# Moving small steps of a fused convolution and Mamba block between the engines of a NeuronCore

## The chip, the core and the metric

One Trainium2 chip, one of its cores. The metric is the device time of one execution in microseconds. The kernel before takes 17902.42 us (median of 3 runs, 17888.45 to 17912.59).

## What is computed

The input x is 4 x 256 x 128 x 128, float32. Two layers follow each other, each with its residual:

```
x = x + involution_like(group_norm(x))            # layer 0: 9 taps, weights from a pooled map
x = x + vss_block(group_norm(x))                  # layer 1
# layer 1, tokens of 256 channels, cut into 4 chunks of 64:
xn  = layernorm(x) * g_norm + b_norm
ym  = mamba(xn chunk)       # in-projection, causal conv of 4, silu, softplus(dt), scan of 16 states,
                            # y = sum_n h_n*C_n + D*xc, times silu(z), out-projection
yn  = layernorm(ym); yn = gelu(yn @ fc1) @ fc2 + b2
ym  = yn + skip_scale * xn  # the mixing sum
y   = silu(batch_norm(ym @ W_out))
```

## The kernel before

A first stage makes the statistics and weights of layer 0, a second computes layer 0 and writes its result to a buffer in HBM (`x1_scratch`), laid out by unit. The third, the scan stage, is nine tenths of the time. It runs over 128 units of T = 512 pixels. The 256 channels of a pixel lie on 128 partitions in two halves j; each half carries two chunks c of 64 channels, each scanned over 128 inner channels and 16 states. So a unit has 2 x 2 x 16 = 64 rows q. For each row:

- ScalarE makes the decay exp(dt * a_n) (line 640),
- VectorE multiplies B's row by dt*x (`drive_q`, line 1103) and scans (`scan_q`, line 1112),
- GpSimd multiplies the state by C's row (`product`, line 423) and keeps the last column (line 417),
- TensorE adds the product to y in PSUM with an identity matmul (`total`, line 848).

B and C rows are broadcast from HBM to all partitions by SyncE, two rows at a time (`load_bc`, line 297). The load of B waits for VectorE's use of the old rows, the load of C for GpSimd's product; they stand on one queue, B ahead of C of the same pair. The buffer holds 8 rows of each.

Each engine has its own program, a loop over units written out by hand. A unit is 2 x 32 slots; slot s of half j handles row 32j+s, VectorE multiplies one row ahead, ScalarE is six rows ahead, TensorE four behind. Between the rows stand the steps of the neighbouring half units, at slots given by constants: F_ for the front (in-projection, conv, dt), B_ for the back (out-projection, second norm, MLP), U_ for what comes once a unit. Those that the change touches:

- The group norm of a token. `norm_centre` (VectorE, line 1065), `norm_rstd` (ScalarE), then `norm_scale` on VectorE at slots 12 and 30 (line 1072): xhat = xl * c_gn * rstd. ScalarE's `norm_out` (line 547) adds the bias and writes xn, two halves of which SyncE then copies to the other partitions (`shift`, line 322, behind the loads of rows 28 and 40). `skip_path` (line 621) makes xk = c_skip * xhat + c_kb.
- dt, by softplus: ScalarE relu and abs, exp (line 577, slot 12), GpSimd `relu_plus_e` (line 429, slots 12 and 13), ScalarE log (line 585), GpSimd `dt_rest` (line 437, slots 15, 16) and `dt_sum` (line 443, slots 18, 19). VectorE multiplies dt by x at the start of each 16 rows (`dt_x`, line 1079).
- The second norm. ScalarE's `y_rstd` (line 605, slot 13) leaves its factor in PSUM bank V; VectorE's `y_norm` (line 1083, slot 19) multiplies. fc1 on TensorE at slot 20 (its last quarter, line 822, at 23), GELU on ScalarE at 22, fc2 at 26 (line 828).
- `mix_in` (VectorE, line 1089, slot 28): xi = fc2's result in PSUM + xk. Then `w_out` on TensorE, `final` on ScalarE (line 628) into fin.
- The residual: SyncE loads it (`load_res`, line 303), GpSimd adds it to fin (`result`, line 449, slot 33), SyncE stores fin (`store_out`, line 308, behind the loads of rows 48 and 49).

Of the kernel before, what the change touches and what calls it, by code (L numbers as in the profile page):

```python
# [13 lines left out]
P = 128  # L14
# [22 lines left out]
F_Z, F_ZC, F_CONV, F_SILU, F_BC, F_BCC, F_DT, F_ABS, F_E, F_LN = 0, 1, 2, 7, 8, 9, 10, 11, 12, 13  # L37
F_X1, F_X2, F_DTS = 12, 15, 18
B_YZ, B_OUTP, B_YMC, B_YVAR, B_YRSTD, B_YN = LAG + 1, 9, 10, 11, 13, 19
B_FC1, B_GELU, B_FC1L, B_FC2, B_XI, B_XK = 20, 22, 23, 26, 28, 29  # L40
U_HAT, U_MEAN, U_CEN, U_SQ, U_VAR, U_RSTD, U_XG, U_XN = 3, 4, 5, 6, 7, 8, 12, 14
U_XG1, U_WOUT, U_FIN, U_RES = 30, 29, 31, 1
# [33 lines left out]
def build(nc, x, w_conv, gamma, beta, g_norm, b_norm, g_norm1, b_norm1, W_inT, W_cv, b_conv, W_xp, W_xpT, W_dtT,  # L76
          b_dt, A_log, D_par, W_outpT, skip, W_fc1T, b_fc1, W_fc2T, b_fc2, W_outT, bn_g, bn_b, bn_m, bn_v, out):
    with ExitStack() as ctx:
# [10 lines left out]
        AW = (2 * RING + 3 * DEEP + 6) * T  # L89
# [15 lines left out]
        xres = arena[:, o:o + 2 * T]  # L105
        gel = [arena[:, o + 2 * T:o + 4 * T], arena[:, o + 4 * T:o + 6 * T]]
        assert o + 6 * T <= AW

# [56 lines left out]
        c_kb = sb("c_kb", [P, NJ])  # L165
        xk = sb("xk", [P, NJ, T])
# [53 lines left out]
        u_wout, u_fin, u_res, u_xr, u_out = [sem(f"u_{n}") for n in ("wout", "fin", "res", "xres_loaded", "stored")]  # L220
# [21 lines left out]
        def _(sp):  # L242
# [58 lines left out]
            def load_res(u):  # L301
                sp.wait_ge(u_res, u + 1)
                sp.dma_start(xres.rearrange("p (a j t) -> p a j t", a=1, j=NJ),
                             x1s[bass.ds(u, 1)].rearrange("u p j t -> p u j t")).then_inc(u_xr, 16)

            def store_out(b, t, u):
                sp.wait_ge(u_res, u + 2)
                sp.dma_start(outv[bass.ds(b, 1), :, :, bass.ds(t * T, T)].rearrange("b p j t -> p b j t"),
                             fin[:, :, :].rearrange("p (a j) t -> p a j t", a=1)).then_inc(u_out, 16)
# [37 lines left out]
            def turn(b, t, v):  # L347
                load_res(v)
                for g in range(whole):
                    load_bc(v + 1, g)  # L350
                    beside(v + 1, g)
                    if g == late:
                        store_out(b, t, v)
# [14 lines left out]
            load_res(NU - 1)  # L368
# [4 lines left out]
        def _(pool):  # L373
# [28 lines left out]
            pool.sem_inc(u_res, 1)  # L402
# [42 lines left out]
            def result(u):  # L445
                pool.wait_ge(u_fin, u + 1)
                pool.wait_ge(u_xr, (u + 1) * 16)
                for j in range(NJ):
                    ins = pool.tensor_tensor(fin[:, j, :], xres[:, j * T:(j + 1) * T], fin[:, j, :], ALU.add)
                ins.then_inc(u_res, 1)  # L450

            def emit(u):
                if exists(u):
                    keep_flag(u)
                for j in range(2):
                    fu, fj = next_of(u, j)
                    for s in range(NQ):
                        if exists(u):
                            product(u, j * NQ + s)
                        for c in range(2):  # L460
                            if s == F_X1 + c and exists(fu):
                                relu_plus_e(fu, fj, c)
                            if s == F_X2 + c and exists(fu):
                                dt_rest(fu, fj, c)
                            if s == F_DTS + c and exists(fu):
                                dt_sum(fu, fj, c)
                        if j == 1 and s == U_RES and exists(u - 1):
                            result(u - 1)
# [10 lines left out]
        def _(act):  # L479
# [61 lines left out]
            def norm_out(u, j):  # L541
                if not (isinstance(u, int) and u == 0):
                    act.wait_ge(u_hist, 2 * (u - 1) + j + 1)
                act.wait_ge(u_xg, NJ * u + j + 1)
                for c in range(2):
                    rows = slice(c * DM, (c + 1) * DM)
                    ins = act.activation(xn[rows, j, c, 3:], xhat[rows, j, :], ACT.Identity, bias=c_bn[rows, j:j + 1])
                ins.then_inc(u_xn, 1)
# [51 lines left out]
            def y_rstd(u, j):  # L600
# [4 lines left out]
                act.activation(PS[:, V_BANK, :], ysq[:, :], ACT.Exp, scale=-0.5).then_inc(p_yrs, 1)  # L605
# [10 lines left out]

            def skip_path(u, j):
# [4 lines left out]
                               scale=c_skip).then_inc(p_xk, 1)  # L622
# [20 lines left out]
            def emit(u):  # L643
                for j in range(2):
                    fu, fj = next_of(u, j)
                    bu, bj = last_of(u, j)
                    for s in range(NQ):
# [8 lines left out]
                        if exists(bu):  # L656
                            for step, at in ((y_copy, B_YMC), (y_rstd, B_YRSTD), (gelus, B_GELU)):
                                if s == at:
                                    step(bu, bj)
# [10 lines left out]
                        if j == 0:  # L670
                            if s == U_XG1 and exists(u + 1):
                                history(u + 1, 1)
                            if s == U_XG1 + 1 and exists(u + 1):
# [13 lines left out]
        def _(pe):  # L687
# [136 lines left out]
            def fc2(u, j):  # L824
                pe.wait_ge(p_gel, 2 * u + j + 1)
                for h in range(2):
                    for c in range(2):
                        ins = pe.matmul(PS[c * DM:(c + 1) * DM, V_BANK, :], wfc2[:, h, :], gel[h][:, c * T:(c + 1) * T],
                                        start=(h == 0), stop=(h == 1))
# [60 lines left out]
        def _(dve):  # L890
# [89 lines left out]
            for j in range(NJ):  # L980
                link(dve.scalar_tensor_tensor(out=c_kb[:, j:j + 1], in0=c_bn[:, j:j + 1], scalar=c_skip, in1=c_b2,
                                              op0=ALU.mult, op1=ALU.add))
            dve.wait_ge(s_pp, 1)
# [85 lines left out]
            def norm_scale(u, j):  # L1069
                dve.wait_ge(u_rstd, u + 1)  # L1070
                wait(dve, p_xk, 2 * (u - 1) + j + 1)
                dve.scalar_tensor_tensor(out=xhat[:, j, :], in0=xl[:, j * T:(j + 1) * T], scalar=c_gn[:, j:j + 1],
                                         in1=rstd[:, :], op0=ALU.mult, op1=ALU.mult).then_inc(u_xg, 1)

# [5 lines left out]

            def y_norm(u, j):
                dve.wait_ge(p_yrs, 2 * u + j + 1)
                dve.tensor_tensor(yn[:, :], yn[:, :], PS[:, V_BANK, :], ALU.mult).then_inc(p_yn, 1)  # L1083

            def mix_in(u, j):
                s = 2 * u + j
                dve.wait_ge(p_f2, s + 1)
                dve.wait_ge(p_xk, s + 1)
                dve.tensor_tensor(xi[:, j, :], PS[:, V_BANK, :], xk[:, j, :], ALU.add).then_inc(p_xi, 1)
# [32 lines left out]
            def emit(u):  # L1122
                for j in range(2):
                    fu, fj = next_of(u, j)
                    bu, bj = last_of(u, j)
                    for s in range(NQ):
# [9 lines left out]
                        if j == 0 and exists(u + 1):  # L1136
                            if s == U_CEN:
                                norm_centre(u + 1)
                            if s == U_XG:
                                norm_scale(u + 1, 0)  # L1140
                            if s == U_XG1:
                                norm_scale(u + 1, 1)
                        if exists(bu):
                            if s == B_YN:
                                y_norm(bu, bj)
                            if s == B_XI:
                                mix_in(bu, bj)
# [3 lines left out]
            with dve.Fori(1, NU - 1) as u:  # L1151
                emit(u)
# [33 lines left out]
```

## Time and profile before

| | |
|---|---|
| median of 3 runs | 17902.42 us |
| the profiled execution, its own time | 17908.17 us |
| its span, first to last instruction | 17906.5 us |
| scan stage | from about 1700 us to the end |
| busy share of the span: VectorE, TensorE, GpSimd, ScalarE | 97, 82, 74, 68% |

A profile names engines PE (TensorE), DVE (VectorE), ACT (ScalarE), POOL (GpSimd), SP (SyncE). A row of the timeline view gives start and duration, and in brackets the idle time of the engine before it with what ended it. Durations of neighbours overlap a little, so the pace of a stream is read from one start to the next.

### The profile page before, as it was taken

How to read it: one execution, taken by the hardware profiler on the slowest of the kernel's cores; microseconds unless marked ns; L12 is line 12 of the kernel's file. 1: busy time of each engine (PE TensorE's matmuls, PEld its weight loads, DVE VectorE, ACT ScalarE, POOL GpSimd, SP SyncE). 2: the span in 40 equal slices, each digit the busy share in tenths (PEclk: the TensorE clock that was granted, in tenths of full speed). 3: DMA queues.
4: the chain of work that ended last, by engine and by line, in shares of the span. 5: the costliest groups of instructions: out<-in, count | busy, mean ns of one | idle time of the engine just before them, and what ended most of it. 6: DMA issues, size and time to landing. Idle time of an engine off the chain costs nothing.

```text
span 17906.5 us, 195737 instructions
## 1 busy us (share of the span) xinstructions
PE 14739.6 (82%) x32306; PEld 5493.1 (31%) x32306; DVE 17362.2 (97%) x19618; ACT 12098.0 (68%) x16084; POOL 13332.3 (74%) x14289
## 2 busy tenths in 40 slices
PE   1777888888888888888888888888888888888888
PEld 0332333333333333333333333333333333333332
DVE  8888999999999999999999999999999999999999
ACT  0112777777777777777777777777777777777776
POOL 0002888888888888888888888888888888888887
PEclk9898999999999999999999999999999999999998
DMA  4234888888888888888888888888888888888887
GB/s 172 111 112 147 285 284 285 283 285 288 282 286 283 283 283 282 285 283 287 283 286 282 289 282 286 282 281 283 283 283 283 284 281 287 284 287 279 287 280 264
DMA packets 1353746, 4807.93 MB, mean 269 GB/s; under 512 B 157016, under 2 KB 157536, under 8 KB 1337312
## 3 DMA queue, kind: packets, MB, share of 16 engines
q1 hardware_dynamic: 1336288, 4740.33, 77.5%
q0 software_dynamic: 17408, 67.11, 1.0%
q14 instruction: 40, 0.33, 0.0%
q8 instruction: 10, 0.16, 0.0%
HBM read 4571.69 MB, written 167.77 MB: 265 GB/s over the span
## 4 chain that ended last, share of the span: by engine, by line
DVE 32%; issue 29%; POOL 15%; ACT 10%; PE 9%; DMA 2%; DVEq 2%; SPq 0%; POOLq 0%; ACTq 0%
DVE arena L1112 17%; POOL arena L423 11%; PE PS L848 5%; DVE arena L1041 4%; DVE PS L1103 4%; ACT arena L640 3%; POOL rlu L429 2%; DMA arena<-bc_scratch 2%; PE PS L845 2%; DVE PS L1079 1%; ACT wlog L587 1%; POOL init L417 1%; ACT vab L585 1%; DVE xl L1065 1%; DVE bnst L915 1%
## 5 line engine op out<-in xcount | busy, mean ns | idle before, releaser
L423 POOL TENSOR_TENSOR arena<-arena 128x512 f32<-128x512 f32 x8192 | 10537.7, 1294 | 1028.1 <-DVE arena L1112 899.0
L1112 DVE TENSOR_TENSOR_SCAN arena<-arena,init,PS 128x512 f32<-128x512 f32 x8192 | 10423.3, 1272 | 2.9 <-ACT arena L640 0.5
L848 PE MATMUL PS<-arena,ident 128*128 128x512 f32 x16384 | 8431.8, 646 | 564.9 <-POOL arena L423 564.7
L640 ACT ACTIVATE arena<-dt,aneg 128x512 f32<-128x512 f32 x8192 | 5468.8, 712 | 1212.9 <-DVE arena L1112 1185.4
L1103 DVE TENSOR_TENSOR PS<-arena,PS 128x512 f32<-128x512 f32 x8192 | 5559.2, 679 | 178.5 <-DVE PS L1079 105.4
L848 PEld LDWEIGHTS PS<-arena,ident 128*128 128x128 f32 x16384 | 3203.9, 205 | 5659.9 <-issue 3590.6
L417 POOL TENSOR_TENSOR init<-arena,keepc 128x2 f32<-128x2 f32 x4096 | 844.6, 206 | 1255.4 <-DVE arena L1112 1253.4
L845 PE MATMUL PS<-xc,dgd 128*128 128x512 f32 x1024 | 849.4, 924 | 901.9 <-DVE yz L1120 901.9
L815 PE MATMUL PS<-yn,wfc 64*128 64x512 f32 x1536 | 806.7, 927 | 611.1 <-DVE yn L1083 611.1
L396 POOL DMA_DIRECT2D x_scratch<-arena x64 | 48.4, 756 | 1578.0 <-DVEq L1045 1543.8
L613 ACT ACTIVATE arena<-PS,cols 128x512 f32<-128x512 f32 x512 | 323.7, 683 | 1311.0 <-PE PS L822 1311.0
L733 PE MATMUL PS<-arena,dgw 128*128 128x512 f32 x2048 | 940.6, 620 | 314.1 <-DVE dgw L1027 170.0
L429 POOL TENSOR_TENSOR rlu<-rlu,vab 128x512 f32<-128x512 f32 x512 | 649.8, 1269 | 652.5 <-ACT vab L577 652.5
L774 PE MATMUL PS<-xn,wconv 128*128 128x512 f32 x2048 | 991.9, 606 | 162.9 <-ACT vab L556 162.9
L1041 DVE SCALAR_TENSOR_TENSOR arena<-arena,w 128x2048 f32<-128x2048 f32 x320 | 752.6, 2352 | 29.2 <-DVE arena L1034 16.6
L505 ACT ACTIVATE arena<-arena,coef 128x2304 f32<-128x2304 f32 (+1 forms) x64 | 145.9, 2280 | 854.7 <-DVEq L1044 854.3
L585 ACT ACTIVATE vab<-wlog 128x1024 f32<-128x1024 f32 x256 | 270.6, 1057 | 649.5 <-POOL rlu L429 649.5
L733 PEld LDWEIGHTS PS<-arena,dgw 128*128 128x128 f32 x2048 | 399.9, 198 | 854.1 <-issue 670.0
L845 PEld LDWEIGHTS PS<-xc,dgd 128*128 128x128 f32 x1024 | 205.2, 250 | 1471.9 <-DVE yz L1120 1471.4
L437 POOL TENSOR_TENSOR rlu<-rlu,wlog 128x512 f32<-128x512 f32 x512 | 650.4, 1270 | 2.4 <-ACT wlog L587 2.4
L443 POOL TENSOR_TENSOR dt<-vab,rlu 128x512 f32<-128x512 f32 x512 | 651.0, 1272 | 0.0
L774 PEld LDWEIGHTS PS<-xn,wconv 128*128 128x128 f32 x2048 | 378.2, 193 | 745.7 <-issue 723.5
(154 smaller groups left out, 13552.9 us busy)
## 6 DMA issues: line engine op xcount, KB each, us to landing
arena<-bc_scratch SPq DMA_DIRECT2D x8192, 512.0 KB, 4.9
xn<-xn SPq DMA_DIRECT2D x512, 128.5 KB, 4.3
arena<-in_x SPq DMA_DIRECT2D x64, 1024.0 KB, 4.5
x_scratch<-arena POOLq DMA_DIRECT2D x64, 1024.0 KB, 4.6
xl<-x_scratch SPq DMA_DIRECT2D x128, 512.0 KB, 7.8
arena<-x_scratch SPq DMA_DIRECT2D x128, 512.0 KB, 5.5
out_y<-fin SPq DMA_DIRECT2D x128, 512.0 KB, 5.9
arena<-in_x SPq DMA_DIRECT2D x48, 1152.0 KB, 4.9
```

The source lines that it names most:

```text
L417: pool.tensor_tensor(init[:, q - 1:q + 1], hst[:, r - 1:r + 1, T - 1:T].rearrange("p r a -> p (r a)"), keepc[:, :].to_broadcast([P, 2]), A ...
L423: pool.tensor_tensor(prod[:, r, :], hst[:, r, :], crep[:, q % RING, :], ALU.mult).then_inc(q_prod, 1)
L429: pool.tensor_tensor(rlu[:, t], rlu[:, t], vab[:, t], ALU.add).then_inc(p_x1, 1)
L640: act.activation(decay[:, q % DEEP, :], dt[:, j, c * T:(c + 1) * T], ACT.Exp, scale=aneg[:, n:n + 1]).then_inc(q_exp, 1)
L733: ins = pe.matmul(PS[:, 4 * (k % 2) + rb, :].rearrange("p (r c) -> p r c", c=WW), dgw[:, j, i, :], xh[k % 2][:, 4 * rb + dy:4 * rb + dy + ...
L774: ins = pe.matmul(W[c], wconv[:, c, k, :], xn[:, j, c, 2 * k + 1:2 * k + 1 + T], start=(k == 0), stop=(k == 1))
L815: ins = pe.matmul(dst, wfc1[c * DM:(c + 1) * DM, h * P:(h + 1) * P], yn[c * DM:(c + 1) * DM, :], start=True, stop=True)
L845: pe.matmul(PS[:, Y_BANK, :], dgd[:, :], xc[:, j, c * T:(c + 1) * T], start=True, stop=False, skip_group_check=True)
L848: pe.matmul(PS[:, Y_BANK, :], ident[:, :], prod[:, q % DEEP, :], start=False, stop=(n == NS - 1), skip_group_check=True).then_inc(q_sum, 1)
L1041: link_b(dve.scalar_tensor_tensor(out=acc, in0=xh[k % 2][:, dy:dy + PR, dx:dx + WW], scalar=w9[:, bass.ds(w0 + tap, 1)], in1=acc, op0=ALU. ...
L1103: dve.tensor_tensor(PS[:, drive_bank(q), :], brep[:, q % RING, :], PS[:, DU_BANK, :], ALU.mult).then_inc(q_drv, 1)
L1112: dve.tensor_tensor_scan(hst[:, q % DEEP, :], decay[:, q % DEEP, :], PS[:, drive_bank(q), :], init[:, q:q + 1], ALU.mult, ALU.add).then_in ...
```

## The change

Slots and places change; of each function that moves only what differs is shown.

```diff
-F_Z, F_ZC, F_CONV, F_SILU, F_BC, F_BCC, F_DT, F_ABS, F_E, F_LN = 0, 1, 2, 7, 8, 9, 10, 11, 12, 13
-F_X1, F_X2, F_DTS = 12, 15, 18
-B_YZ, B_OUTP, B_YMC, B_YVAR, B_YRSTD, B_YN = LAG + 1, 9, 10, 11, 13, 19
-B_FC1, B_GELU, B_FC1L, B_FC2, B_XI, B_XK = 20, 22, 23, 26, 28, 29
-U_HAT, U_MEAN, U_CEN, U_SQ, U_VAR, U_RSTD, U_XG, U_XN = 3, 4, 5, 6, 7, 8, 12, 14
-U_XG1, U_WOUT, U_FIN, U_RES = 30, 29, 31, 1
+F_Z, F_ZC, F_CONV, F_SILU, F_BC, F_BCC, F_DT, F_ABS, F_E, F_LN = 0, 1, 2, 7, 8, 9, 10, 11, 12, 14
+F_X1, F_X2, F_DTS = 13, 17, 19
+B_YZ, B_OUTP, B_YMC, B_YVAR, B_YRSTD, B_YN = LAG + 1, 9, 10, 11, 13, 15
+B_FC1, B_GELU, B_FC1L, B_FC2, B_XI, B_XK = 18, 20, 21, 24, 26, 29
+U_HAT, U_MEAN, U_CEN, U_SQ, U_VAR, U_RSTD, U_XG, U_XN, U_XN1 = 3, 4, 5, 6, 7, 8, (11, 30), 13, 31
+U_WOUT, U_FIN, U_RES = 29, 31, 3
...
-            def load_res(u):
-                sp.wait_ge(u_res, u + 1)
-                sp.dma_start(xres...
             def store_out(b, t, u):
-                sp.wait_ge(u_res, u + 2)
+                sp.wait_ge(u_res, u * 16 + 16)
...
             def result(u):
                 pool.wait_ge(u_fin, u + 1)
-                pool.wait_ge(u_xr, (u + 1) * 16)
-                for j in range(NJ):
-                    ins = pool.tensor_tensor(fin[:, j, :], xres[:, j * T:(j + 1) * T], fin[:, j, :], ALU.add)
-                ins.then_inc(u_res, 1)
+                pool.dma_start(fin[:, :, :].rearrange("p (a j) t -> p a j t", a=1),
+                               x1s[bass.ds(u, 1)].rearrange("u p j t -> p u j t"), accum_op=ALU.add).then_inc(u_res, 16)
+
+            def y_norm(u, j):
+                pool.wait_ge(p_yrs, 2 * u + j + 1)
+                pool.tensor_tensor(yn[:, :], yn[:, :], yrs[:, :], ALU.mult).then_inc(p_yn, 1)
+
+            def norm_scale(u, j):
+                pool.wait_ge(u_rstd, u + 1)
+                wait(pool, p_xk, 2 * (u - 1) + j + 1)
+                pool.tensor_tensor(xhat[:, j, :], xl[:, j * T:(j + 1) * T], rstd[:, :], ALU.mult).then_inc(u_xg, 1)
...
-                    ins = act.activation(xn[rows, j, c, 3:], xhat[rows, j, :], ACT.Identity, bias=c_bn[rows, j:j + 1])
+                    ins = act.activation(xn[rows, j, c, 3:], xhat[rows, j, :], ACT.Identity, bias=c_bn[rows, j:j + 1],
+                                         scale=c_gn[rows, j:j + 1])
...
-                act.activation(PS[:, V_BANK, :], ysq[:, :], ACT.Exp, scale=-0.5).then_inc(p_yrs, 1)
+                act.activation(yrs[:, :], ysq[:, :], ACT.Exp, scale=-0.5).then_inc(p_yrs, 1)
...
+            def mix_out(u, j):
+                act.wait_ge(p_f2, 2 * u + j + 1)
+                act.activation(xi[:, j, :], PS[:, V_BANK, :], ACT.Copy).then_inc(p_xi, 1)
...
             def fc2(u, j):
+                pe.wait_ge(p_xk, 2 * u + j + 1)
                 pe.wait_ge(p_gel, 2 * u + j + 1)
                 for h in range(2):
                     for c in range(2):
-                        ins = pe.matmul(PS[c * DM:(c + 1) * DM, V_BANK, :], wfc2[:, h, :], gel[h][:, c * T:(c + 1) * T],
-                                        start=(h == 0), stop=(h == 1))
+                        pe.matmul(PS[c * DM:(c + 1) * DM, V_BANK, :], wfc2[:, h, :], gel[h][:, c * T:(c + 1) * T],
+                                  start=(h == 0), stop=False)
+                for c in range(2):
+                    rows = slice(c * DM, (c + 1) * DM)
+                    ins = pe.matmul(PS[rows, V_BANK, :], ident[rows, rows], xk[rows, j, :], start=False, stop=True)
                 ins.then_inc(p_f2, 1)
...
-            with dve.Fori(1, NU - 1) as u:
+            with nc.Fori(1, NU - 1, engines=bass.OrderedEngineSet([mybir.EngineType.DVE]),
+                         head_slot={mybir.EngineType.DVE: 0}) as u:
```

VectorE's `norm_scale`, `y_norm` and `mix_in` are gone. The factor c_gn moves into ScalarE's scale operands (in `skip_path` as c_kg = c_gn * c_skip). SyncE no longer calls `load_res`, and the arena is 1024 columns shorter. `mix_out` stands at ScalarE's slot 26; `norm_scale` at GpSimd's slots 11 and 30 of the first half, `y_norm` at 15 of each half, `result` at slot 35. The loop on VectorE begins at slot 0 of a block of instructions.

## Rows read from the trace of the kernel before

**Rows 1.** The page, busy time, share of span and instructions of each engine.

```profile
PE 14739.6 (82%) x32306; PEld 5493.1 (31%) x32306; DVE 17362.2 (97%) x19618; ACT 12098.0 (68%) x16084; POOL 13332.3 (74%) x14289
```

**Rows 2.** Busy time by window (us and count: PE, PEld, DVE, ACT, POOL).

```profile
6000.00:10000.00 4000.00, 3391.44 (x7477) 1250.51 (x7475) 3945.34 (x4557) 2956.88 (x3962) 3290.17 (x3513) 0.92 0.83 284
```

**Rows 3.** Groups by line and form, VectorE, 6000 to 10000 us (busy, mean ns, idle before).

```profile
L1112 DVE TENSOR_TENSOR_SCAN arena<-arena,init,PS 128x512 f32<-128x512 f32 x2026 | 2577.9, 1272 | 0.9 <-ACT arena L640 0.2
...
L1079 DVE TENSOR_TENSOR PS<-dt,xc 128x512 f32<-128x512 f32 x127 | 117.6, 926 | 0.0
...
L1072 DVE SCALAR_TENSOR_TENSOR xhat<-xl,cols,rstd 128x512 f32<-128x512 f32 x64 | 46.6, 728 | 0.0
L1089 DVE TENSOR_TENSOR xi<-PS,xk 128x512 f32<-128x512 f32 x63 | 42.4, 673 | 8.7 <-PE PS L828 8.7
```

**Rows 4.** Waits of VectorE, 6000 to 10000 us (total, times, longest).

```profile
DVE PS L1103 <- DMA arena<-bc_scratch: 16.4, 14, 2.7
DVE xi L1089 <- PE PS L828: 8.7, 15, 0.9
```

**Rows 5.** Timeline of GpSimd in one unit, start and duration.

```profile
8036.61 1.27 POOL L429 TENSOR_TENSOR rlu<-rlu,vab 128x512 f32<-128x512 f32 x1 [4.46 <-ACT vab L577]
...
8054.49 2.53 POOL L423 TENSOR_TENSOR arena<-arena 128x512 f32<-128x512 f32 x2
...
8079.59 2.50 POOL L423 TENSOR_TENSOR arena<-arena 128x512 f32<-128x512 f32 x2
```

**Rows 6.** Timeline of VectorE: first scans of three units, steps of one.

```profile
7880.98 1.27 DVE L1112 TENSOR_TENSOR_SCAN arena<-arena,init,PS 128x512 f32<-128x512 f32 x1
...
8006.07 1.27 DVE L1112 TENSOR_TENSOR_SCAN arena<-arena,init,PS 128x512 f32<-128x512 f32 x1
...
8044.24 0.67 DVE L1083 TENSOR_TENSOR yn<-yn,PS 128x512 f32<-128x512 f32 x1
8044.82 0.69 DVE L1103 TENSOR_TENSOR PS<-arena,PS 128x512 f32<-128x512 f32 x1
...
8061.60 0.67 DVE L1089 TENSOR_TENSOR xi<-PS,xk 128x512 f32<-128x512 f32 x1
8062.71 0.70 DVE L1103 TENSOR_TENSOR PS<-arena,PS 128x512 f32<-128x512 f32 x1 [0.44 <-DMA arena<-bc_scratch]
...
8066.27 0.73 DVE L1072 SCALAR_TENSOR_TENSOR xhat<-xl,cols,rstd 128x512 f32<-128x512 f32 x1
8066.92 1.77 DVE L1079 TENSOR_TENSOR PS<-dt,xc 128x512 f32<-128x512 f32 x1
...
8511.31 1.27 DVE L1112 TENSOR_TENSOR_SCAN arena<-arena,init,PS 128x512 f32<-128x512 f32 x1
```

**Rows 7.** Groups by line and form, GpSimd, TensorE, ScalarE, 6000 to 10000 us.

```profile
L429 POOL TENSOR_TENSOR rlu<-rlu,vab 128x512 f32<-128x512 f32 x128 | 162.5, 1270 | 142.6 <-ACT vab L577 142.6
...
L828 PE MATMUL PS<-arena,wfc 128*64 128x512 f32 x504 | 122.0, 605 | 0.0
...
L597 ACT ACTIVATE yn<-PS 128x512 f32<-128x512 f32 x64 | 38.1, 595 | 41.7 <-PE PS L799 41.7
```

**Rows 8.** The page: DMA issue on GpSimd, and landings (KB, us).

```profile
L396 POOL DMA_DIRECT2D x_scratch<-arena x64 | 48.4, 756 | 1578.0 <-DVEq L1045 1543.8
...
x_scratch<-arena POOLq DMA_DIRECT2D x64, 1024.0 KB, 4.6
xl<-x_scratch SPq DMA_DIRECT2D x128, 512.0 KB, 7.8
```

**Rows 9.** Timeline of SyncE's issues: B rows 30, and the store.

```profile
7929.77 7.38 SPq L297 DMA_DIRECT2D arena<-bc_scratch  x7
...
8057.48 9.59 SPq L297 DMA_DIRECT2D arena<-bc_scratch  x9
...
8091.18 0.40 SPq L308 DMA_DIRECT2D out_y<-fin  x1
...
8562.67 6.95 SPq L297 DMA_DIRECT2D arena<-bc_scratch  x7
```

## Prediction made before the run

> **What bounds the kernel now.** I read the busy times first: VectorE 97% of the span, GpSimd 74%, ScalarE 68%, TensorE 82% [rows 1]. That is an average over three stages, so next the window from 6000 to 10000 us, which lies wholly in the scan stage: VectorE is busy 3945 of 4000 us, TensorE 3391, GpSimd 3290, ScalarE 2957 [rows 2]. The scan stage is a stream of 128 equal units (512 pixels each). In this window there are 2026 scans [rows 3], 64 to a unit, so 31.66 units, and one lasts 4000 / 31.66 = 126.4 us. The rest of VectorE's time is seen in its waits: 16.4 us for rows of B that have not landed (14 times) and 8.7 us for TensorE's second MLP product ahead of the mixing sum (15 times) [rows 4]. So VectorE's own instructions set the pace, and what leaves it shortens a unit, until another wait takes over.
>
> The second thing to see is how near that next wait is. The scan at line 1112 feeds GpSimd's product (line 423); SyncE may load the next rows of C only when GpSimd has finished with the old ones, and the load of the next rows of B stands behind that load on the same queue. So a GpSimd that falls behind delays the data that VectorE multiplies at line 1103. GpSimd does fall behind once in each half of a unit: at 8036.61 it has stood 4.46 us waiting for ScalarE's exponential, and from there to the end of product 21 at 8054.49 + 1.27 = 8055.8 it stands no more, 19.1 us for fifteen instructions of 1.27 [rows 5].
>
> **The change part by part**, for one unit.
>
> Off VectorE. The two scalings of the group norm (line 1072) go; from the start of one to the start of what follows it is 8066.27 to 8066.92, 0.65 us. The two products of the second norm (line 1083) go: 8044.24 to 8044.82, 0.58 us. The two mixing sums (line 1089) go; in the timeline they last 0.67 us like the norm's product, so 0.58 us of pace each too [rows 6]. Sum: 2 x 0.65 + 2 x 0.58 + 2 x 0.58 = 3.62 us. With the mixing sum goes VectorE's wait for TensorE, and the 14 waits for B rows stand right behind it (the one at 8062.71, [rows 6]), where the account has to be made anew. Both are (8.7 + 16.4) / 31.66 = 0.79 us. Removed in all: 4.4 us a unit.
>
> Onto GpSimd. Four products of the form 128x512, 1270 ns each in duration like line 429 [rows 7], come; two residual adds of the same form go, and in their place stands one DMA issue, 0.76 us in the only rows that show one on this engine [rows 8]. GpSimd's busy time in a unit is 3290 / 31.66 = 103.9 us; it becomes about 103.9 + 4 x 1.25 - 2 x 1.25 + 0.8 = 107.2. Against a unit of 124 us that is 86%: not the bound on average. What counts is the queue from the exponential on. Before, GpSimd does from 8036.61 on: product 13, the six steps of dt, products 14 to 21, fifteen instructions. After, product 13 stands ahead of the first dt step (F_X1 is 13 instead of 12) and fills time in which GpSimd waits anyway, while the second norm's product comes in behind product 15. Fifteen again, so product 21 ends at the same time. The scaling at slot 11 falls into the same idle 4.46 us (one product and it make 2.5). So GpSimd is no later than before; but VectorE is earlier, and that is the catch. Should the exponential come so early that product 13 is not covered, 1.25 us is added.
>
> The waits that this adds. On GpSimd products stand behind each of them. The scaling waits for the root of slot 8, three slots old. The second norm's product waits for ScalarE's root, which now follows the exponential within some 1.8 us, while GpSimd reaches it five instructions, 6.3 us, after it. The first `dt_rest` comes seven instructions, 8.8 us, after it; ScalarE by then has the root and xn in front of the logarithm, four instructions like line 597 of 0.6 us [rows 7], and two decays and three instructions of twice the width, in all some 7 us: in time, with under 2 us to spare. TensorE's fc2 waits for xk, made half a unit earlier. ScalarE waits for fc2 at its slot 26, six decays ahead of VectorE. fc1, GELU and fc2 move two slots up: the last quarter of fc1 now stands before the start of the next 16 rows, which waits for VectorE's gate, and no more behind it. None of these is late for VectorE; they go at nothing, and rival B prices the tight one.
>
> The new wait. B rows 30 and 31 are the tight ones, because two copies of xn's halves stand ahead of them on SyncE. Their issue is at 7929.77, 8057.48 and 8562.67, and the first scans of those units are at 7880.98, 8006.07 and 8511.31: 48.8, 51.4 and 51.4 us into the unit [rows 6, 9]. The wait at 8062.71 ended with the landing, so landing takes 5.2 us there. VectorE asked for these rows at 8062.71 - 0.44 = 8062.27. In front of that the change takes away one scaling, one norm product and one mixing sum, 0.65 + 0.58 + 0.58 = 1.81 us, and some 0.1 us of the sum's own wait; it would ask at 8060.4, 54.3 us into the unit. The rows land 48.8 + 5.2 = 54.0 us in (no wait) in the first of these units, and 56.6 in the two others (2.3 us of wait). The plain mean is 1.5 us. The two copies are still in flight and lengthen the landing in some units, so I take 1.8 us, with 0 and 3.5 as ends (3.5 is 2.3 plus the one GpSimd instruction that may come on top). In the second half of the unit no copies stand there, and only 1.2 us is taken away from VectorE; I take no wait.
>
> VectorE's product of dt and x (line 1079) has both inputs in SBUF. It lasts 926 ns on average where its neighbours of the same shape last 673, and 1.77 us at 8066.92, when GpSimd is at work [rows 3, 6]: one of the two waits for the other. Four of these remain; GpSimd is a little busier, but the scaling that stood before one of them is gone. I take no change, and 0.5 us a unit either way for the range. The Trainium skill says the same in GPSIMD Engine Reference, Key points: contention arises with VectorE instructions that have two SBUF inputs. The same section speaks against this change, since it calls VectorE about twice as fast for elementwise work; by it alone five microseconds of GpSimd are bought for four of VectorE, and the sum would be no gain once GpSimd sets the pace, which the 86% above does not bear out.
>
> TensorE and ScalarE. The residual of the MLP is added by two products with the identity per half unit, four in a unit, in pairs on separate quarters of the array. Line 828 shows such pairs: 504 instructions in 122.0 us, 0.24 each [rows 7], and the form has two passes, so 8 x 0.24 = 1.9 us on an engine busy 107 of 126 us. Two copies out of PSUM come to ScalarE, 0.60 us each like line 597 [rows 7], on an engine busy 93 of 126. Neither is late for VectorE; cost nothing. If that cover were gone, they would cost 1.9 and 1.2 us.
>
> The accumulating transfer. Before, a load of 512 KB and two adds; after, one transfer that adds to fin, then the store waits for its landing. The store stands on SyncE ahead of the unit's last 14 loads of B and C. It was issued at 8091.18 [rows 9], and the transfer would be issued behind product 35, which began at 8079.59 [rows 5] behind the two adds that now go: near 8078.5. So 12.5 us are free, and 3 more until VectorE needs the rows behind the store. No row shows an accumulating transfer. GpSimd's plain stores of 1 MB land in 4.6 us, the 512 KB load of xl in 7.8 [rows 8]; as it must read both ends I bound it by 4.6 and twice 7.8 = 15.6. I take 8, nearest to the load of the same size and source: hidden. At 15.6 it costs 0.1 us a unit. The Trainium skill, DMA: Bandwidth & Descriptors, section Anatomy of one DMA, has a fit of 2.0 us plus bytes / 436e3, by which 512 KB would take an estimated 3.2 us, hidden as well.
>
> The loop head. It aligns VectorE's loop alone. The turn shows no wait in the rows of VectorE's waits [rows 4]; between -0.1 and +0.2 us a unit, I take 0.
>
> Sum: 4.4 - 1.8 = 2.6 us a unit. Over the 126 units of the loop 328 us. The tail gains nothing and gets a transfer instead of two adds, +5 us. The profiled execution took 17908.2 us (span 17906.5), so 17908 - 328 + 5 = 17585; the median of the runs lies 6 us lower: 17579.
>
> **The rivals.**
> A, no new wait: the B rows land in time, because GpSimd's queue gets shorter or because the residual load (512 KB) has left SyncE. For: VectorE waits for them in only 14 of 32 units now. Against: the three issue times. Then 4.4 to 5.0 us a unit: 17902 - 126 x 4.7 + 5 = 17315.
> B, GpSimd's backlog grows: product 13 is not covered in most units, or a dt step waits for ScalarE's logarithm, which now stands behind the second norm's root and xn. Then the wait is 3.5 us and the gain 0.9: 17794.
> C, slower than before: the transfer holds SyncE. Everything on that queue stands behind the store; from a landing of 12.5 + 3 = 15.5 us on, each microsecond is one of VectorE's, 126 us in all. The gain is gone at 18.1 us of landing; at 20 us it gives 17579 + 4.5 x 126 = 18146. Against it: the bounds of 4.6 and 15.6.
> D, the change does nothing: the removed instructions only uncover an equal wait (4.4 us at the B rows, or at GpSimd). It needs landings 58.7 us into a unit; 17900.
>
> **How the numbers follow.** Forecast 17579: 0.50, own range 17450 to 17700. A 0.23, B 0.12, C 0.08, D 0.07. What a measurement of this kernel can tell from no change is about 0.2%, 36 us. Faster: forecast, A, and nearly all of B: 0.84. Same 0.07, slower 0.09 (C and a little of B). The range leaves out C, D and the far end of A: 17260 to 17810.
>
> **What would show it.** The unit's length should fall from 126.4 to about 123.8 us; the six instructions are gone from VectorE's groups; its wait for the B rows should rise from 16.4 to about 57 us in 4000 us, nearly all of it at rows 30 and 31; there should be no wait at the rows behind the store; the accumulating transfer should land in under 12 us. If the waits for B rows stay near 16 us, A was right; if they appear at rows 50 and 51 behind the store, C; if GpSimd's first dt step no longer waits for ScalarE, B.

## The result and the profile after

The kernel after takes 17707.06 us (median of 4 runs, 17698.77 to 17712.93), before 17905.42 us beside it; the ratio is 0.989, 95% interval 0.9873 to 0.9907. It is 1.1% faster, and 198 us of the forecast 326 arrived. That lies inside the whole range of 17260 to 17810 us, but 7 us outside the range of the forecast itself (17450 to 17700), and nearer to rival B's 17794 than to 17579. The profiled execution took 17704.09 us, its span is 17702.6.

The page of the kernel after, busy time of each engine, as in [rows 1]:

```profile
PE 15041.6 (85%) x33330; PEld 5667.5 (32%) x33330; DVE 16904.8 (95%) x18851; ACT 12256.7 (69%) x16340; POOL 13695.8 (77%) x14673
```

VectorE's busy time fell by 457 us, its share to 95%: the span fell by 204 us only, so some 250 us of that came back as time in which VectorE stands. The same window as in [rows 2], kernel after:

```profile
6000.00:10000.00 4000.00, 3521.08 (x7824) 1315.57 (x7823) 3883.54 (x4425) 3031.18 (x4074) 3416.25 (x3656) 0.89 0.85 288
```

VectorE's groups in that window, and then its waits, to be held beside [rows 3] and [rows 4]. Line numbers have shifted: in the kernel after, line 1089 is the product of dt and x (before 1079), and no more the mixing sum.

```profile
L1112 DVE TENSOR_TENSOR_SCAN arena<-arena,init,PS 128x512 f32<-128x512 f32 x2052 | 2608.9, 1271 | 0.0
...
L1089 DVE TENSOR_TENSOR PS<-dt,xc 128x512 f32<-128x512 f32 x129 | 120.3, 933 | 0.0
L1120 DVE TENSOR_TENSOR yz<-PS,sz 128x512 f32<-128x512 f32 x128 | 86.3, 675 | 42.6 <-PE PS L863 42.6
```

```profile
DVE PS L1103 <- DMA arena<-bc_scratch: 45.1, 32, 3.3
DVE yz L1120 <- PE PS L863: 42.6, 44, 1.6
```

There are 2052 scans, so 32.06 units of 124.8 us, against 126.4 before. The three groups of scaling, second norm and mixing sum are gone. The wait for B rows comes 32 times, once a unit, and makes 45.1 / 32.06 = 1.41 us. The second row is new: `y_gate`, VectorE's product of y and silu(z), now waits for TensorE's sum of the products, 42.6 / 32.06 = 1.33 us a unit. Of its four places in a unit (slots 5, 21, 37 and 53) two wait: by the window's timelines, slot 37 in all of its 32 turns, 28.8 us, and slot 21 in 12 of 32, 13.9 us. The account closes within 12 us: 3.62 (instructions) + 0.79 (old waits) - 1.41 - 1.33 = 1.67 us a unit, 210 us over 126 units.

Where the wait of the gate at slot 37 comes from is seen in one unit. Timeline of the kernel after, all engines, start and duration (the unit's first scan is at 7942.54):

```profile
7990.78 2.51 POOL L416 TENSOR_TENSOR arena<-arena 128x512 f32<-128x512 f32 x2
...
7992.52 1.12 SPq L318 DMA_DIRECT2D xn<-xn  x2
7993.74 17.30 SPq L298 DMA_DIRECT2D arena<-bc_scratch  x12
...
7999.35 0.70 DVE L1103 TENSOR_TENSOR PS<-arena,PS 128x512 f32<-128x512 f32 x1 [1.23 <-DMA arena<-bc_scratch]
...
8003.08 1.64 POOL L416 TENSOR_TENSOR arena<-arena 128x512 f32<-128x512 f32 x1 [0.35 <-DVE arena L1112]
...
8003.95 3.60 PE L851 MATMUL PS<-xi,wout 128*128 128x512 f32 x8
...
8004.67 1.27 POOL L450 TENSOR_TENSOR xhat<-xl,rstd 128x512 f32<-128x512 f32 x1
...
8005.98 1.64 ACT L553 ACTIVATE xn<-xhat,cols 64x512 f32<-64x512 f32 x2 [1.31 <-POOL xhat L450]
...
8007.65 1.28 ACT L639 ACT_TABLE_LOAD   x1
8008.94 1.45 ACT L639 ACTIVATE fin<-PS,cols 128x512 f32<-128x512 f32 x2
...
8010.53 1.13 PE L775 MATMUL PS<-xn,win 64*128 64x512 f32 x4 [0.41 <-ACT fin L639]
...
8014.08 1.98 PE L785 MATMUL PS<-xn,wconv 128*128 128x512 f32 x4 [0.50 <-ACT vab L563]
...
8015.90 1.02 PE L863 MATMUL PS<-arena,ident 128*128 128x512 f32 x2
...
8016.95 0.69 DVE L1120 TENSOR_TENSOR yz<-PS,sz 128x512 f32<-128x512 f32 x1 [0.67 <-PE PS L863]
```

The first row is products 21 and 22 on GpSimd. B rows 30 and 31 are issued 7993.74 - 7942.54 = 51.2 us into the unit, behind the two copies, as before in such a unit [rows 6, 9], and VectorE stands 1.23 us for them. Then the chain that the prediction did not follow: scan 30, GpSimd's product 30, behind it the second scaling (line 450), for which ScalarE's xn waits 1.31 us; behind xn a table load of 1.28 us and ScalarE's final, for which the in-projection waits (line 775, 0.41 us); behind that the convolution; behind that the sum of row 31 (line 863), which the gate needs. That sum and that gate in the kernel before, in the unit that begins at 8006.07 [rows 6]:

```profile
8076.76 1.02 PE L848 MATMUL PS<-arena,ident 128*128 128x512 f32 x2
...
8081.30 0.67 DVE L1120 TENSOR_TENSOR yz<-PS,sz 128x512 f32<-128x512 f32 x1
```

Before, the sum ended 71.7 us into the unit and the gate began at 75.2, with 3.5 us to spare. After, VectorE asks at 73.7 us (8016.95 - 0.67), 1.5 us earlier, and the sum ends at 74.4, 2.7 us later. The two use up the spare time and 0.7 us more.

The accumulating transfer is seen by its line: issue 883 ns, landing 9.8 us in the median and 11.0 at most.

```profile
L440 POOL DMA_DIRECT2D fin<-x_scratch x128: 871/883/917, 1881.2 to 17693.9; - x128
...
DMA to landing us min/median/max: 5.5/9.8/11.0
```

### The profile page after: what moved, and what is told of

Read it like the earlier page. It is cut to its first block, busy times and chain, and to the rows that moved or that the text cites. A ratio compares the mean times of both kernels' runs of the same rounds, so it can differ in the third digit from the quotient of the medians.

```text
span 17702.6 us, 197530 instructions
## 1 busy us (share of the span) xinstructions
PE 15041.6 (85%) x33330; PEld 5667.5 (32%) x33330; DVE 16904.8 (95%) x18851; ACT 12256.7 (69%) x16340; POOL 13695.8 (77%) x14673
## 4 chain that ended last, share of the span: by engine, by line
issue 26%; DVE 26%; POOL 22%; PE 12%; ACT 10%; DMA 2%; DVEq 1%; POOLq 1%; ACTq 0%; SPq 0%
POOL arena L416 16%; DVE arena L1112 14%; PE PS L863 6%; DVE arena L1057 4%; ACT arena L651 4%; DVE PS L1103 3%; DMA arena<-bc_scratch 2%; PE PS L860 2%; POOL init L410 1%; POOL rlu L422 1%; ACT xn L553 1%; POOL rlu L430 1%; POOL xhat L450 1%; ACT L639 1%; DVE arena L1050 1%
## 5 line engine op out<-in xcount | busy, mean ns | idle before, releaser
L863 PE MATMUL PS<-arena,ident 128*128 128x512 f32 x16384 | 8292.6, 643 | 13.5 <-POOL arena L416 13.5
L863 PEld LDWEIGHTS PS<-arena,ident 128*128 128x128 f32 x16384 | 3259.8, 206 | 4974.0 <-issue 3799.0
L410 POOL TENSOR_TENSOR init<-arena,keepc 128x2 f32<-128x2 f32 x4096 | 779.8, 190 | 942.2 <-DVE arena L1112 940.0
L826 PE MATMUL PS<-yn,wfc 64*128 64x512 f32 x1536 | 762.2, 880 | 684.9 <-POOL yn L445 684.9
L860 PE MATMUL PS<-xc,dgd 128*128 128x512 f32 x1024 | 886.9, 962 | 480.5 <-DVE yz L1120 480.5
L833 PE MATMUL PS<-yn,wfc 64*128 64x512 f32 x512 | 529.4, 1136 | 485.3 <-ACT arena L617 484.8
L626 ACT ACTIVATE xi<-PS 128x512 f32<-128x512 f32 x256 | 152.8, 597 | 1040.0 <-PE PS L844 1040.0
L553 ACT ACTIVATE xn<-xhat,cols 64x512 f32<-64x512 f32 x512 | 413.9, 808 | 304.9 <-POOL xhat L450 301.5
```

The costliest lines, as they stand in the source:

```text
L410: pool.tensor_tensor(init[:, q - 1:q + 1], hst[:, r - 1:r + 1, T - 1:T].rearrange("p r a -> p (r a)"), keepc[:, :].to_broadcast([P, 2]), A ...
L860: pe.matmul(PS[:, Y_BANK, :], dgd[:, :], xc[:, j, c * T:(c + 1) * T], start=True, stop=False, skip_group_check=True)
L863: pe.matmul(PS[:, Y_BANK, :], ident[:, :], prod[:, q % DEEP, :], start=False, stop=(n == NS - 1), skip_group_check=True).then_inc(q_sum, 1)
```

## The experiments

All ratios are against the kernel before; each comes from runs of both kernels on one chip, but not all rows from the same chip. Waits are VectorE's in the window 6000 to 10000 us. `a_` kernels are the kernel after with the edit shown.

| kernel | ratio [95%] | wait for B rows | wait at the gate |
|---|---|---|---|
| before | 1 | 16.4 | 0 |
| after | 0.9890 [0.9873, 0.9907] | 45.1 | 42.6 |
| a_copies24 | 0.9979 [0.9970, 0.9989] | 0 | 42.7 |
| a_copies24_psum | 0.9747 [0.9730, 0.9763] | 0 | 62.7 |
| a_mlp_late | 0.9901 [0.9885, 0.9918] | 51.5 | 57.8 |
| a_no_identity | 0.9897 [0.9881, 0.9914] | 48.5 | 44.9 |
| a_old_residual | 0.9899 [0.9883, 0.9916] | 57.8 | 50.0 |
| a_plain_loop | 0.9897 [0.9881, 0.9914] | 47.8 | 43.4 |
| a_scale_late | 0.9837 [0.9821, 0.9853] | 55.1 | 18.0 |
| a_scale_late_c24 | 0.9863 [0.9846, 0.9879] | 0 | 21.2 |
| a_relu12 | 1.0044 [1.0028, 1.0061] | 52.8 | 91.9 |
| a_relu14 | 0.9752 [0.9736, 0.9768] | 37.0 | 35.1 |
| a_both | 0.9680 [0.9664, 0.9696] | 36.1 | 4.7 |
| a_both_c24 | 0.9636 [0.9620, 0.9652] | 0 | 11.2 |

**The copies ahead of the tight load.**

```diff
-S_LOADX, S_STORE, S_SHIFT = 0, 22, (28, 40)
+S_LOADX, S_STORE, S_SHIFT = 0, 22, (24, 40)
```

> The kernel after, with the two copies of xn's first half issued behind the loads of rows 24 and 25 instead of 28 and 29. Theory (two new waits, one of them for B rows 30 and 31, 1.4 us a unit, because the copies stand ahead of them): that wait falls from 45 us in 4000 us to under 10, the unit from 124.8 to 123.4 us, the time to about 17530 us (17500 to 17600, the upper end if the wait for TensorE at the gate takes some of it). Rival (the accumulating transfer, which lands after 9.8 us, is what keeps the gain small): no change beyond 30 us.

The wait for B rows vanished, as the theory said, and the kernel became slower than the kernel after: 17876.53 us, where 17530 was expected; the ratio rose by 0.9% (0.9979 beside 0.9890). The rival, no change beyond 30 us, did not come about either. The loss is in no row of waits. VectorE's product of dt and x (line 1089), by its line, min, median and max in ns, in a_copies24:

```profile
L1089 DVE TENSOR_TENSOR PS<-dt,xc x127: 673/1598/3862, 6002.6 to 9981.9; 128x512 f32<-128x512 f32 x127
```

In the kernel after the same line has a median of 675 and a maximum of 1716. Its mean rose from 933 to 1706 ns; four times a unit that is 3.1 us lost for the 1.41 us won at the B rows, which accounts for the slower unit. Where the 3.8 us stand is seen in the timelines of VectorE and GpSimd of a_copies24 at slot 31:

```profile
8051.45 2.49 POOL L416 TENSOR_TENSOR arena<-arena 128x512 f32<-128x512 f32 x2
...
8053.91 0.18 POOL L410 TENSOR_TENSOR init<-arena,keepc 128x2 f32<-128x2 f32 x1
8054.06 2.49 POOL L416 TENSOR_TENSOR arena<-arena 128x512 f32<-128x512 f32 x2
8054.51 3.83 DVE L1089 TENSOR_TENSOR PS<-dt,xc 128x512 f32<-128x512 f32 x1
...
8056.51 1.27 POOL L450 TENSOR_TENSOR xhat<-xl,rstd 128x512 f32<-128x512 f32 x1
...
8058.54 0.70 DVE L1103 TENSOR_TENSOR PS<-arena,PS 128x512 f32<-128x512 f32 x1 [0.20 <-DVE PS L1089]
```

GpSimd works from 8051.45 to 8057.78 without a gap, on two-input products. VectorE's instruction is counted as busy from 8054.51, but ends 0.56 us after GpSimd's queue does. Here it did not get its turn between two GpSimd instructions, only behind the last. Both inputs of it lie in SBUF, by the code. So the theory of the first experiment fell short: the wait for B rows had been a pause in which GpSimd's queue ran out, and without it VectorE met that queue.

It does not always wait so long. At slot 47 of the same unit GpSimd also goes on without a pause, and VectorE's product gets in behind the one instruction that is running:

```profile
8087.25 1.27 POOL L422 TENSOR_TENSOR rlu<-rlu,vab 128x512 f32<-128x512 f32 x1
...
8087.47 1.61 DVE L1089 TENSOR_TENSOR PS<-dt,xc 128x512 f32<-128x512 f32 x1
...
8088.48 1.73 POOL L416 TENSOR_TENSOR arena<-arena 128x512 f32<-128x512 f32 x1
```

It lasts 1.61 us, and it is GpSimd's next product that is lengthened, from 1.27 to 1.73 us. What decides between the two cases no run here shows.

**Is it the second SBUF input?** The same kernel, with the second input taken from PSUM; dt times x is not computed.

```diff
-dve.tensor_tensor(PS[:, DU_BANK, :], dt[:, j, t], xc[:, j, t], ALU.mult)
+dve.tensor_tensor(PS[:, DU_BANK, :], dt[:, j, t], PS[:, DU_BANK, :], ALU.min)
```

> a_copies24 with the second input of VectorE's product of dt and x taken from PSUM (its own earlier result, by a minimum) instead of from SBUF; dt times x is left out of the computation by this. Theory (what lengthens this instruction is its second SBUF input, for which it waits through GpSimd's queue): all of them last 0.7 us instead of up to 3.8, and slot 30 of VectorE falls from 5.8 to about 2.7 us; what is late next there may take some of it back, so the unit is 124.5 us or less (126.3 in a_copies24), 17640 us or less. Rival (it waits for dt, a semaphore or a DMA): still 3.8 us.

Its line in a_copies24_psum:

```profile
L1089 DVE TENSOR_TENSOR PS<-dt,PS x130: 665/673/678, 6013.1 to 9975.5; 128x512 f32<-128x512 f32 x130
```

None of 130 lasts longer than 678 ns, and the ratio falls from 0.9979 to 0.9747 (17444.32 us). The values differ, but no semaphore and no DMA was changed, so the rival is out: it is the second input in SBUF. The gate waits more here (62.7 us, 51.7 of it at slot 37); that this is because VectorE comes earlier is argued, not tested.

**The queue's length.**

```diff
-U_HAT, U_MEAN, U_CEN, U_SQ, U_VAR, U_RSTD, U_XG, U_XN, U_XN1 = 3, 4, 5, 6, 7, 8, (11, 30), 13, 31
+U_HAT, U_MEAN, U_CEN, U_SQ, U_VAR, U_RSTD, U_XG, U_XN, U_XN1 = 3, 4, 5, 6, 7, 8, (11, 2), 13, 5
-S_LOADX, S_STORE, S_SHIFT = 0, 22, (28, 40)
+S_LOADX, S_STORE, S_SHIFT = 0, 22, (28, 46)
...
-                            if j == 0 and s == U_XG[i] and exists(u + 1):
+                            if j == i and s == U_XG[i] and exists(u + 1):
...
-                        if j == 0:
+                        if j == 1:
                             if s == U_XN1 - 1 and exists(u + 1):
                                 history(u + 1, 1)
```

This is a_scale_late; a_scale_late_c24 has (24, 46) for the copies.

> The kernel after with GpSimd's second scaling of the group norm moved from slot 30 to slot 34, ScalarE's xn of that half from slot 31 to 37, its copies from row 40 to row 46. Theory (the gate at slot 37 waits for the sum of row 31, which stands in TensorE's program behind the in-projection, which waits for ScalarE's final, which stands behind xn, which waits for this scaling): the gate's wait at slot 37 falls from 0.9 us a unit to under 0.2, the wait for B rows stays at 1.4, about 17600 us, 0.983 of before. Rival (TensorE's own backlog holds the gate): less than 40 us gained.

> The same with the copies of the first half behind rows 24 and 25. In a_copies24 VectorE's product of dt and x at slot 31 lasted 3.8 us, while GpSimd ran product 30 to the end, product 31's predecessor and the scaling without a gap. Theory (a VectorE instruction with two SBUF inputs gets its turn only when GpSimd's unbroken queue ends): with the scaling out of that queue it lasts one GpSimd instruction less, 2.6 us, and the unit is 1.2 us shorter than in a_copies24, 125.1 us. Rival (the length comes from elsewhere, TensorE's clock or a DMA write): it stays at 3.8 us.

The wait at the gate fell from 42.6 to 18.0 us, and the ratio from 0.9890 to 0.9837 (17616.19 us), some 95 us. By slot, the wait at slot 37 fell from 28.8 to 4.7 us, 0.15 a unit, as the theory said, and the one at slot 21 stayed (13.3 beside 13.9). So the chain through the scaling is the cause of most of the wait at slot 37 and of nothing at slot 21. The edit takes the scaling and ScalarE's own work for xn out of that chain together; what each of them costs is not told apart. The wait for B rows, which was to stay at 1.4 us a unit, rose to 55.1 / 32.23 = 1.71 and took part of the gain back. In a_scale_late_c24 the longest product of dt and x is 0.96 us shorter, 2899 ns instead of 3862, with two GpSimd instructions beside it instead of three:

```profile
L1090 DVE TENSOR_TENSOR PS<-dt,xc x129: 667/1590/2899, 6009.5 to 9996.2; 128x512 f32<-128x512 f32 x129
```

**When GpSimd's queue begins.** One number, the slot of GpSimd's first dt step: 13 in the kernel after, 12 (as before) in a_relu12, 14 in a_relu14.

```diff
-F_X1, F_X2, F_DTS = 13, 17, 19
+F_X1, F_X2, F_DTS = 12, 17, 19
```

In a_relu14 the line reads `F_X1, F_X2, F_DTS = 14, 17, 19`.

> The kernel after with GpSimd's first step of dt at slots 12 and 13, as before. The prediction priced this: with product 13 no longer done while GpSimd waits, 1.25 us more in GpSimd's queue. Theory (the queue's length is paid one for one at B rows 30 and 31): the wait for B rows rises from 1.4 to 2.7 us a unit, 17790 to 17860 us. Rival (the slot of this step does not matter): 17700 us.

> The kernel after with GpSimd's first step of dt (the sum of relu and exponential) at slots 14 and 15 instead of 13 and 14. Theory (GpSimd's queue from the exponential on sets both the wait for B rows 30 and 31 and the length of the product of dt and x beside it): product 14 and product 46 are done while GpSimd waits anyway; the product of dt and x at slot 47 falls from 1.7 to 0.7 us, the wait for B rows from 1.4 to 0.6 us a unit; 17480 to 17600 us. Rival (the steps of dt come too late for ScalarE's decays, or a gap at one place becomes a wait at the next): 17680 us or more.

The slot matters more than expected. With 12 the change is a loss, 1.0044 of before: 0.0154 above the kernel after, 276 us of 17900 or 2.2 us a unit for one GpSimd instruction more in the queue, not 1.25. The rows of waits show why. The B rows, where the theory looked for the price, went from 45.1 to 52.8 us only, but the gate from 42.6 to 91.9 (slot 21 from 13.9 to 43.0, slot 37 from 28.8 to 49.0):

```profile
DVE yz L1120 <- PE PS L863: 91.9, 54, 3.0
DVE PS L1103 <- DMA arena<-bc_scratch: 52.8, 34, 4.0
```

The second norm's product stands in that queue too; fc1 waits for it on TensorE, and the sum of row 15, which the gate of slot 21 needs, stands behind fc1. With 14 the gate of slot 21 waits no more (the 35.1 us that are left stand at slot 37), and no product of dt and x is long (674 ns median, 686 at most). The latter is the larger part of the gain: the mean of that line falls from 933 to 674 ns, 1.04 us a unit, and the two waits fall by 0.25 and 0.27 us. The time is 17469.59 us, below the expected 17480.

**Both edits, and then the copies again.** a_both has the diff of a_scale_late and `F_X1, F_X2, F_DTS = 14, 17, 19`.

> Both of the above, the scaling at slot 34 and the dt steps one slot later, copies behind rows 28 and 46. If the two waits are independent, their gains add: 17400 to 17500 us. If they stand in one chain (what leaves one is waited for at the other), the gain is that of the better of the two within 40 us.

The gains add, and a little more: 0.9680, where 0.9890 less 0.0053 (a_scale_late) less 0.0138 (a_relu14) gives 0.9699. The 17337.79 us lie below the expected 17400 to 17500. The 4.7 us left at the gate stand at slot 37. a_both_c24 differs from it in one number.

```diff
-S_LOADX, S_STORE, S_SHIFT = 0, 22, (28, 46)
+S_LOADX, S_STORE, S_SHIFT = 0, 22, (24, 46)
```

> a_both with the copies of the first half behind rows 24 and 25. Its wait for B rows 30 and 31 is 1.0 us a unit. Theory (without that wait VectorE meets GpSimd's queue at the product of dt and x of slot 31): the wait for B rows goes to 0.1 or less, this product grows from 0.7 to 1.9 or more, the time stays within 60 us of a_both, 17340 us. Rival (GpSimd's queue has ended by then): 17220 us.

Here the rival was right: 17246.17 us, 0.9636 of before, with the longest product of dt and x at 775 ns. With the shorter queue VectorE's product meets next to nothing of it, so taking the wait for the B rows away pays. The move of the first copy that cost 0.9% on the kernel after gains 0.4% here (0.9636 beside 0.9680). The window of a_both_c24, then its waits at VectorE:

```profile
6000.00:10000.00 4000.00, 3582.58 (x8052) 1337.47 (x8051) 3958.67 (x4554) 3097.89 (x4191) 3523.88 (x3763) 0.90 0.88 296
```

```profile
DVE PS L1104 <- DVE PS L1090: 27.8, 132, 0.2
DVE yz L1121 <- PE PS L864: 11.2, 17, 1.2
```

**What does not matter.**

```diff
-B_FC1, B_GELU, B_FC1L, B_FC2, B_XI, B_XK = 18, 20, 21, 24, 26, 29
+B_FC1, B_GELU, B_FC1L, B_FC2, B_XI, B_XK = 20, 22, 23, 26, 28, 29
```

> The kernel after, with fc1, GELU, fc2 and the copy of the mixing sum at the slots of before (20, 22, 23, 26, 28); the second norm stays at slot 15. Theory (TensorE's backlog holds the gate at slots 21 and 37, and what stands at slot 21 only takes the place of the wait for B rows): the gate's wait at slot 21 goes, the wait for B rows grows by as much, the gate at slot 37 keeps or grows its wait; 17690 to 17800 us. Rival (the earlier fc1, which waits for GpSimd ahead of the sum of row 15, is the cause of the whole gate wait of 1.3 us a unit): 17540 us.

```diff
-                        pe.matmul(PS[c * DM:(c + 1) * DM, V_BANK, :], wfc2[:, h, :], gel[h][:, c * T:(c + 1) * T],
-                                  start=(h == 0), stop=False)
-                for c in range(2):
-                    rows = slice(c * DM, (c + 1) * DM)
-                    ins = pe.matmul(PS[rows, V_BANK, :], ident[rows, rows], xk[rows, j, :], start=False, stop=True)
+                        ins = pe.matmul(PS[c * DM:(c + 1) * DM, V_BANK, :], wfc2[:, h, :], gel[h][:, c * T:(c + 1) * T],
+                                        start=(h == 0), stop=(h == 1))
```

> The kernel after without the two products with the identity that add xk (left out: the skip path and its bias do not enter the result). Theory (the gate waits for a TensorE that is in arrears): TensorE has 1.9 us a unit less to do in front of slot 37, the gate's wait there falls from 0.9 to under 0.3 us a unit, time 17600 to 17640 us. Rival (the gate waits on ScalarE's final, held by the scaling on GpSimd): no change, 17690 to 17710 us.

By the ratio neither can be told from the kernel after. In a_mlp_late the theory held in the main: with fc1 two slots later the gate of slot 21 waits for nothing, the wait for B rows grows by 6.4 us to 51.5 (by 13.9 was expected), and slot 37 waits 57.8 instead of 28.8, so the wait only moves. The theory's price for a_no_identity, which leaves out the skip path, did not come: slot 37 waits 30.0 us, so these two products do not hold the gate. TensorE's granted clock was 0.921 in a_mlp_late and 0.893 in the kernel after, by the list of cores, and the ratios are 0.9901 and 0.9890; these two runs give no sign that the clock sets the time.

```diff
-            def store_out(b, t, u):
-                sp.wait_ge(u_res, u * 16 + 16)
+            def load_res(u):
...
+            def store_out(b, t, u):
+                sp.wait_ge(u_res, u + 2)
...
-                pool.dma_start(fin[:, :, :]..., accum_op=ALU.add).then_inc(u_res, 16)
+                for j in range(NJ):
+                    ins = pool.tensor_tensor(fin[:, j, :], xres[:, j * T:(j + 1) * T], fin[:, j, :], ALU.add)
```

> The kernel after with the residual loaded by SyncE and added by two GpSimd instructions as before (line 303 and line 449 of before), everything else as after. Theory (the accumulating transfer is hidden): within 30 us of the kernel after, 17680 to 17740 us. Rival (its 9.8 us landing and its traffic cost): 50 to 170 us faster than the kernel after. Third case (it is worth something, since GpSimd loses two instructions of 1.25 us): 30 to 150 us slower.

```diff
-            with nc.Fori(1, NU - 1, engines=bass.OrderedEngineSet([mybir.EngineType.DVE]),
-                         head_slot={mybir.EngineType.DVE: 0}) as u:
+            with dve.Fori(1, NU - 1) as u:
```

> The kernel after with VectorE's loop written as before, without the aligned head. Theory (the turn of the loop costs 0.1 us and no fetch stands in it in the profile of before): within 20 us of the kernel after. Rival (without the alignment the loop now falls across one more block of instructions, and each turn waits for a fetch): 100 us or more slower.

Neither can be told from the kernel after (0.9899 and 0.9897 beside 0.9890, with intervals that overlap). For a_old_residual the median, 17739.48 us, stands on the border of the theory (17740 and less) and the third case, and its waits are the higher ones (57.8 and 50.0 us); that the transfer is worth some 30 us is not excluded.

## Why the prediction was right, and where it was wrong

- **VectorE's instructions set the pace, and six leave it, 3.62 us a unit.** Right: the groups are gone, and the account above closes to 210 us with 198 measured.
- **Product 21 ends at the same time, because product 13 is done in GpSimd's idle time.** Right: it ends 7990.78 + 1.27 - 7942.54 = 49.5 us into the unit beside 8055.8 - 8006.07 = 49.7, and B rows 30 are issued at 51.2 us beside 51.4. The prediction's price for a product 13 that is not covered, 1.25 us a unit, was too small: a_relu12 measured 2.2 us, most of it at the gate.
- **A new wait at B rows 30 and 31, 1.8 us.** Right in place; 1.41 us in size. That the gate's wait at slot 21, which comes first, hides some of it fits a_mlp_late: without that wait the B rows have 51.5 / 31.89 = 1.61 us, half of the difference. The rest stays open.
- **The moved steps: "None of these is late for VectorE; they go at nothing".** This is the step that failed: a wait that was put at nothing measured 1.33 us a unit. It has two parts. At slot 37 (0.90 us) the second scaling, now on GpSimd, ends later, and with it ScalarE's xn and final, TensorE's in-projection and convolution, and the sum that the gate needs; the prediction costed the scaling by its instruction and did not follow who waits for its result. a_scale_late takes this chain away, and 28.8 us become 4.7. At slot 21 (0.43 us) it is fc1, whose move two slots up the prediction had listed: it waits for the second norm's product in GpSimd's queue, and the sum of row 15 stands behind it. In a_mlp_late, with fc1 later, and in a_relu14, with a shorter queue, this wait is gone. Together it is 168 us over 126 units, more than the 128 us between forecast and result; the smaller wait at the B rows makes up for part of it.
- **TensorE's identity products and ScalarE's copies cost nothing.** Right for the products (a_no_identity, 0.9897 beside 0.9890); the copies were not tested by themselves.
- **The dt times x product: no change in the sum.** Right by number (933 ns mean beside 926), and by luck: by the timelines the product at slot 31 fell from 1.27 to 0.68 us in the mean, and the one at slot 47 rose from 1.03 to 1.71. That one of the two engines waits for the other was right; that VectorE can wait for three GpSimd instructions in a row was not seen. The page that the prediction named (the Trainium skill, GPSIMD Engine Reference, Key points) has the contention with VectorE instructions of two SBUF inputs; a_copies24_psum agrees, 678 ns at most beside 3862. The section's other statement, that VectorE is about twice as fast for elementwise work, agrees with 0.67 us for VectorE's product beside 1.27 us for GpSimd's, and did not make the change a loss: GpSimd was busy 3416 of 4000 us, and the ratio is 0.989.
- **The accumulating transfer is hidden.** Right: it lands after 9.8 us beside the forecast 8, and 11.0 at most, under the 12.5 that were free. The estimate of 3.2 us from the Trainium skill, DMA: Bandwidth & Descriptors, Anatomy of one DMA, is not what this accumulating transfer shows in a stage where the DMA engines are busy 85% of the time.
- **The loop head at nothing.** Right within 0.1%.
- **The rivals.** A (no new wait, 17315 us) did not come about, since the wait for B rows rose from 16.4 to 45.1 us. B's 17794 us is nearer to the result than the forecast, but its mechanism is not what cost: product 21 is no later, GpSimd's first dt step still waits for ScalarE (46.7 us in the window, 142.6 before), and the wait at the B rows is below 1.8 us, not 3.5. C was excluded by the landing, D by the measured gain.

Left open: what lets VectorE's product in behind one GpSimd instruction at slot 47 and only behind three at slot 31; what holds the gate of slot 37 in the 4.7 us that remain in a_scale_late and a_both, and in the 11.2 of a_both_c24.

## What to carry to other kernels

When a step moves to an engine with idle time, follow its result through every program that waits for it, not only its own cost: GpSimd was busy 85% of the window, and most of the unforeseen price was in a chain over GpSimd, ScalarE and TensorE back to VectorE. A wait on the bounding engine may be the pause in which another engine's queue runs out, so removing it can make the kernel slower; shorten the queue first (a relu step one slot later, the scaling out of the burst) and remove the wait after. A duration that grows without any wait in the profile is read by min, median and max of its line, with the other engine's timeline beside it.

## What was not expected of the hardware

A VectorE product with two SBUF inputs waited at slot 31 until GpSimd's back-to-back run of two-input products had ended: 3.83 us for 0.67 us of work, with three GpSimd instructions beside it, at most 2.90 with one fewer, 0.68 with one input in PSUM. At slot 47 it waited for one of them only (1.61 us), and the next GpSimd product was lengthened to 1.73 us. The profile counts the waiting as busy. VectorE's scan (one SBUF tensor and a column beside PSUM) and its product with PSUM (one SBUF tensor) kept their 1.27 and 0.68 us beside the same GpSimd work. The accumulating transfer of 512 KB landed after 9.8 us where the plain load of as many bytes took 5.5 in the kernel before (its page, 512 KB from x_scratch into the arena; [rows 8] has the load of xl, 7.8).
